# New instruction orders, earlier gathers and accumulated maxima in a sparse graph layer on 8 cores

## What was changed

The lists of all engines are put in new orders. VectorE sweeps 10, 10, 12 and 10 tiles of the four pieces where it swept 6, 10, 16 and 8, and begins with the first piece; ScalarE sweeps the rest. The first gather is issued after one normalised tile and before the other three. ScalarE normalises tiles 0, 5, 7 and 10 (before: 4, 6, 10). Running maxima by `tensor_tensor` into `hi_max`, and the reduction of `hi_max`, are replaced by three `tensor_scalar` instructions with an accumulated maximum. The reciprocals of the last two groups are issued apart from `row_result`. The number of `keep_awake` matmuls falls from 64 to 57.

```diff
-BY_DVE = (6, 10, 16, 8)
+BY_DVE = (10, 10, 12, 10)
+MAXIMA = ((0, 2), (2, 4), (4, 6))
@@ TensorE
         keep_awake(pe, 14)
         bases(0)
-        keep_awake(pe, 23)
-        w_sum_all()
+        keep_awake(pe, 9)
         indices(0, 0)
         indices(0, 1)
-        keep_awake(pe, 10)
+        keep_awake(pe, 4)
+        w_sum_all()
+        keep_awake(pe, 8)
         transposes(0)
         transposes(1)
-        keep_awake(pe, 10)
+        keep_awake(pe, 15)
         transposes(2)
+        keep_awake(pe, 4)
         transposes(3)
-        keep_awake(pe, 3)
+        keep_awake(pe, 2)
+        bases(1)
+        keep_awake(pe, 1)
         products(0)
-        keep_awake(pe, 3)
-        bases(1)
         products(1)
-        keep_awake(pe, 1)
+        indices(1, 0)
+        indices(1, 1)
         products(2)
         products(3)
-        indices(1, 0)
-        indices(1, 1)
...
@@ ScalarE
         w_deviation()
+        normalise(0)
         deviations(1)
         scale_weight(0)
+        sweep(2)
         scale_weight(1)
+        sweep(3)
         copy_turned(0)
-        sweep(3)
         copy_turned(1)
+        upper_halves(0)
         scale_products(0)
         scale_products(1)
-        upper_halves(0)
         upper_halves(1)
...
         scale_products(9)
+        row_deviation(0)
         scale_products(10)
         scale_products(11)
-        row_deviation(0)
+        row_above(0)
         row_deviation(1)
-        row_above(0)
         row_above(1)
@@ VectorE
-        def maximum_of_own():
-            dve.wait_ge(hi_ready, 2)
-            dve.tensor_tensor(own_max[:, :], hi_bits[:, columns_of(0)], hi_bits[:, columns_of(1)],
-                              ALU.max).then_inc(own_max_taken, 1)
-
-        def maximum_of_own_halves():
-            dve.wait_ge(own_max_taken, 1)
-            dve.tensor_tensor(hi_max[:, :], own_max[:, 0:ROWS], own_max[:, ROWS:], ALU.max).then_inc(max_taken, 1)
-
-        def maximum(p):
-            dve.wait_ge(hi_ready, p + 1)
-            dve.wait_ge(max_taken, p - 1)
-            dve.tensor_tensor(hi_max[:, :], hi_max[:, :], hi_bits[:, columns_of(p)], ALU.max).then_inc(max_taken, 1)
+        def maximum(n):
+            first, end = MAXIMA[n]
+            pairs = slice(columns_of(first).start, columns_of(end - 1).stop)
+            dve.wait_ge(hi_ready, end)
+            dve.tensor_scalar(hi_seen[:, pairs], hi_bits[:, pairs], 0.0, None, ALU.max, ALU.max,
+                              accum_out=extremes[:, 4 + n:5 + n]).then_inc(max_taken, 1)
...
-            dve.wait_ge(max_taken, TILES // 2 - 1)
-            step(dve.tensor_reduce(extremes[:, 2:3], hi_max[:, :], AX.X, ALU.max))
+            dve.wait_ge(max_taken, len(MAXIMA))
...
+        last_sweep = sweep(0)
         last_sweep = sweep(1)
-        last_sweep = sweep(0)
...
         lanes_of(0, 0, placed)
+        lanes_of(0, 1, placed)
         turned_at0 = turns_of(0, placed)
-        lanes_of(0, 1, placed)
+        nodes_of(0, turned_at0)
         statistics(0)
         statistics(1)
         aggregate(0)
-        nodes_of(0, turned_at0)
...
-        coefficients(1)
         index_of(0)
         last_sweep = sweep(2)
+        coefficients(1)
         clip(0)
         last_sweep = sweep(3)
...
         row_sum(2)
+        need_of_general()
         row_statistics(2)
+        row_aggregate(2)
+        row_above(2)
         row_sum(3)
-        row_aggregate(2)
         row_statistics(3)
-        row_above(2)
         row_aggregate(3)
+        scaled = row_scale(2)
         row_above(3)
-        row_result(2)
-        row_result(3)
+        row_result(2, scaled)
+        scaled = row_scale(3)
+        row_result(3, scaled)
@@ GpSimd
         normalise(1)
-        normalise(0)
+        gather(0)
+        normalise(2)
         normalise(3)
-        normalise(2)
         clip(1)
-        gather(0)
         gather(1)
         gather(2)
         gather(3)
         gather(4)
         gather(5)
-        normalise(5)
+        normalise(4)
         gather(6)
-        normalise(7)
+        normalise(6)
         gather(7)
```

More of the change, by code:

```diff
@@ L181, in fast_program @@
     hi_bits = hi[:, :].bitcast(U16)
-    own_max, hi_max = sb("own_max", [P, 2 * ROWS], U16), sb("hi_max", [P, ROWS], U16)
+    hi_seen = sb("hi_seen", [P, G * ROWS + SLOTS * PART], U16)
     w_sb, w_int, w_seen = sb("w_sb", [P, FT, F]), sb("w_int", [P, FT, F], I8), sb("w_seen", [P, 4, 2 * F])
@@ L216, in fast_program @@
     index = sb("index", [P, SLOTS], U32)
-    extremes, amax, over = sb("extremes", [P, 5]), sb("amax", [P, 1]), sb("over", [P, 1])
+    extremes, amax, over = sb("extremes", [P, 4 + len(MAXIMA)]), sb("amax", [P, 1]), sb("over", [P, 1])
     par_landed, par_spread = sem("par_landed"), sem("par_spread")
@@ L233, in fast_program @@
     sr_ready, support_ready = sem("sr_ready"), sem("support_ready")
-    hi_ready, lo_ready, own_max_taken, max_taken = sem("hi_ready"), sem("lo_ready"), sem("own_max"), sem("max_taken")
+    hi_ready, lo_ready, max_taken = sem("hi_ready"), sem("lo_ready"), sem("max_taken")
     counts_ready, base_ready, base_read = sem("counts"), sem("base"), sem("base_read")
@@ L403, in tensor_fast @@
         bases(0)
-        keep_awake(pe, 23)
-        w_sum_all()
+        keep_awake(pe, 9)
         indices(0, 0)
         indices(0, 1)
-        keep_awake(pe, 10)
+        keep_awake(pe, 4)
+        w_sum_all()
+        keep_awake(pe, 8)
         transposes(0)
         transposes(1)
-        keep_awake(pe, 10)
+        keep_awake(pe, 15)
         transposes(2)
+        keep_awake(pe, 4)
         transposes(3)
-        keep_awake(pe, 3)
+        keep_awake(pe, 2)
+        bases(1)
+        keep_awake(pe, 1)
         products(0)
-        keep_awake(pe, 3)
-        bases(1)
         products(1)
-        keep_awake(pe, 1)
+        indices(1, 0)
+        indices(1, 1)
         products(2)
         products(3)
-        indices(1, 0)
-        indices(1, 1)
[L424 to L427, removed]
+        sums(0, 3, lo)
         sums(0, 0, lo)
         sums(0, 0, hi)
[L430 to L441, removed]
+        sums(0, 2, hi)
         sums(1, 1, hi)
         sums(1, 2, hi)
-        sums(2, 1, hi)
+        sums(1, 3, lo)
+        sums(0, 1, hi)
+        sums(0, 2, lo)
+        sums(3, 0, hi)
         sums(2, 3, hi)
+        sums(1, 2, lo)
+        sums(3, 1, hi)
+        sums(1, 1, lo)
+        sums(1, 3, hi)
+        sums(0, 3, hi)
         transposes(4)
         transposes(5)
+        sums(1, 0, hi)
         sums(1, 0, lo)
[L449 to L453, removed]
+        sums(3, 3, hi)
+        sums(2, 0, hi)
+        sums(0, 1, lo)
+        sums(2, 1, hi)
+        sums(2, 2, hi)
         products(4)
@@ L456, in tensor_fast @@
         transposes(7)
+        sums(2, 1, lo)
+        sums(3, 1, lo)
         products(5)
-        sums(3, 3, lo)
-        sums(3, 1, lo)
-        sums(2, 0, lo)
+        sums(3, 2, hi)
+        sums(3, 0, lo)
         products(6)
         products(7)
-        sums(5, 1, hi)
[L464 to L480, removed]
+        sums(2, 0, lo)
+        sums(5, 0, hi)
+        sums(4, 1, lo)
+        sums(4, 0, lo)
+        transposes(8)
+        sums(4, 1, hi)
+        transposes(9)
+        sums(7, 1, hi)
+        sums(6, 0, hi)
+        sums(5, 1, lo)
+        sums(4, 0, hi)
+        sums(7, 0, hi)
+        sums(5, 0, lo)
+        sums(7, 0, lo)
+        sums(6, 0, lo)
+        products(8)
+        transposes(10)
+        sums(6, 1, lo)
+        transposes(11)
+        products(9)
+        sums(7, 1, lo)
+        sums(5, 1, hi)
         sums(6, 1, hi)
-        products(8)
-        products(9)
-        sums(6, 1, lo)
         products(10)
         products(11)
-        flag_sum()
+        sums(8, 3, lo)
         sums(8, 2, hi)
-        sums(9, 2, lo)
         sums(9, 2, hi)
         sums(3, 2, lo)
+        sums(9, 2, lo)
         sums(8, 2, lo)
-        sums(9, 3, lo)
[L494 to L504, removed]
+        sums(2, 2, lo)
+        sums(11, 2, lo)
+        sums(10, 2, hi)
+        sums(10, 2, lo)
+        sums(11, 2, hi)
+        flag_sum()
+        sums(3, 3, lo)
+        sums(10, 3, lo)
+        sums(9, 3, hi)
+        sums(8, 3, hi)
+        sums(10, 3, hi)
+        sums(11, 3, hi)
+        sums(11, 3, lo)
+        sums(2, 3, lo)
+        sums(9, 3, lo)
     def scalar_fast(act):
@@ L578, in scalar_fast @@
         sweep(1)
+        w_sum(0)
         w_square_sum(0)
-        w_sum(0)
         w_sum(1)
@@ L598, in scalar_fast @@
         upper_halves(2)
-        normalise(4)
-        upper_halves(3)
+        normalise(5)
         deviations(3)
         copy_turned(2)
-        normalise(6)
+        normalise(7)
+        upper_halves(3)
         scale_products(4)
         copy_turned(3)
+        deviations(4)
         scale_products(5)
-        deviations(4)
         upper_halves(4)
@@ L612, in scalar_fast @@
         upper_halves(5)
+        copy_turned(4)
         normalise(10)
-        copy_turned(4)
+        scale_products(8)
```

(57 more changed lines are left out.)

## The computation

```python
h = relu(layernorm(x))
q = round(min(h / a, 1) * 15)                       # 4-bit activations
wq = clip(round-to-int((w - mean(w)) / std(w) ...)) # 4-bit weight
support = round(min(relu(q @ wq * scale), 1) * 15)
x1 = x + (adj @ support) * out_scale
h1 = relu(layernorm(x1))
out = x1 + aggregator_factor @ h1                   # h1 itself on the fast path
```

## The kernel as it stood

| what | value |
|---|---|
| median of 3 runs | 65.24 us |
| profiled execution, its own time | 64.9 us |
| span of its slowest core (core 0) | 63.1 us |
| spans of the 8 cores | 60.8 to 63.1 us |
| busy: TensorE, VectorE, ScalarE, GpSimd | 44.5, 48.0, 38.1, 26.6 us |
| granted TensorE clock, mean by core | 0.934 to 0.977 |

### Profiler output for the unedited kernel

How to read it: one execution, slowest core, us unless ns; L and a number is a source line. 1 busy time by engine, 2 the same in 40 slices (tenths; PEclk the granted TensorE clock), 3 DMA queues, 4 the chain that set the end, 5 groups by cost and what they waited for, 6 DMA issues and landing times.

```text
span 63.1 us, 1083 instructions; the slowest of 8 cores (60.8 to 63.1 us)
## 1 busy us (share of the span) xinstructions
PE 44.5 (70%) x294; PEld 25.6 (41%) x294; DVE 48.0 (76%) x132; ACT 38.1 (60%) x84; POOL 26.6 (42%) x53
## 2 busy tenths in 40 slices
PE   0300298039999996699999999998999999950000
PEld 0300163027689894342944444643464433410000
DVE  1750000989987999979879999979899999799910
ACT  0800297699421699969921897898589865913000
POOL 5877800000008196968618688800960000293000
PEclk9999999999999999999999999999999999999955
DMA  0789999999999995157952773620000000004462
GB/s 0 156 275 240 289 270 317 296 376 278 247 313 313 305 380 234 47 130 214 300 187 35 222 214 77 206 70 0 0 0 0 0 0 0 0 5 165 183 261 82
DMA packets 2523, 10.55 MB, mean 167 GB/s; under 512 B 429, under 2 KB 429, under 8 KB 2130
## 3 DMA queue, kind: packets, MB, share of 16 engines
q1 hardware_dynamic: 1872, 7.87, 40.0%
q0 software_dynamic: 640, 2.59, 14.0%
q10 hardware_dynamic: 2, 0.00, 0.0%
HBM read 9.96 MB, written 1.05 MB: 174 GB/s over the span
## 4 chain that ended last, share of the span: by engine, by line
DVE 37%; DMA 25%; PE 23%; issue 8%; ACT 1%; SPq 1%; DVEq 0%
DMA scan<-adj_scan 15%; DMA late_in<-nodes,index 9%; PE psum L317 8%; DVE heaviest L688 6%; PE psum L338 6%; DVE x_bn L646 6%; PE psum L357 4%; DVE hi_max L683 3%; DVE o_bn L795 3%; PE psum L379 3%; DVE x L790 2%; DVE support L663 2%; DVE x_lin L657 2%; DVE index L748 2%; DVE res L820 1%
## 5 line engine op out<-in xcount | busy, mean ns | idle before, releaser
L317 PE MATMUL psum<-ones,ident 128*128 128x256 f16 x64 | 12.0, 357 | 4.6 <-DMA scan<-adj_scan 4.6
L338 PE MATMUL psum<-wq,xqT 128*128 128x512 f16 x48 | 11.7, 379 | 1.0 <-DVE wq L773 1.0
L688 DVE TENSOR_REDUCE heaviest<-scan 128x10 f32<-128x1280 uint32 (+3 forms) x4 | 5.8, 1481 | 6.9 <-DMA scan<-adj_scan 6.9
L317 PEld LDWEIGHTS psum<-ones,ident 128*128 128x128 f16 x64 | 7.7, 125 | 7.4 <-DMA scan<-adj_scan 4.6
L357 PE MATMUL psum<-support,lo 128*128 128x512 f16 x32 | 10.0, 379 | 0.3
L357 PE MATMUL psum<-support,hi 128*128 128x512 f16 x32 | 9.9, 381 | 0.3 <-DVE support L663 0.3
L519 ACT ACTIVATE sr<-psum,sc 128x512 uint16<-128x512 f32 x12 | 8.1, 685 | 2.1 <-PE psum L338 1.4
L947 POOL DMA_INDIRECT late_in<-nodes,index x6 | 7.1, 1190 | 3.3 <-DVE index L748 1.9
L935 POOL TENSOR_SCALAR zq<-x_in,x_lin 128x512 uint8<-128x512 f32 x4 | 3.0, 771 | 12.6 <-DVE x_lin L657 12.6
L525 ACT ACTIVATE scan_sink<-scan 128x128 bf16<-128x128 uint32 x16 | 4.7, 296 | 5.0 <-DMA scan<-adj_scan 5.0
L338 PEld LDWEIGHTS psum<-wq,xqT 128*128 128x128 f16 x48 | 4.2, 97 | 6.3 <-ACT xqT L511 1.8
(11 more groups left out here) (107 smaller groups left out, 79.8 us busy)
## 6 DMA issues: line engine op xcount, KB each, us to landing
scan<-adj_scan SPq DMA_DIRECT2D x2, 1024.0 KB, 11.9
scan<-adj_scan SPq DMA_DIRECT2D x2, 768.0 KB, 14.5
w_sb<-weight SPq DMA_DIRECT2D x2, 512.0 KB, 11.2
x_in<-own_x SPq DMA_DIRECT2D x2, 512.0 KB, 12.9
adj_in<-own_adj SPq DMA_DIRECT2D x1, 1024.0 KB, 21.3
out<-res SPq DMA_DIRECT2D x4, 256.0 KB, 2.4
late_in<-nodes,index POOLq DMA_INDIRECT x8, 4.2
par_row<-scalars ACTq DMA_DIRECT2D x1, 0.0 KB
```

Source lines behind the costliest of these rows:

```text
L317: pe.matmul(keep_ps, ident[:, :], ones[:, :].bitcast(F16), start=True, stop=True)
L338: mm = pe.matmul(psum[:, I_BANK + i % 2, :], xqT[:, p % 2, i % 2 * FT + c, :], wq[:, c, :], start=(c == 0), stop=(c == FT - 1))
L688: return mark(dve.tensor_reduce(heaviest[:, tiles], scan_words[:, tiles, :], AX.X, ALU.max))
```

## Measured

The kernel now needs 5.3% more time.

The changed kernel takes 68.19 us (median of 4 runs, 67.76 to 68.67) beside 65.10 us for the kernel before on the same chip: 1.053 times as long, 95% interval 1.044 to 1.062. The profiled execution took 67.76 us; the spans of its cores are 63.6 to 66.0 us. The slowest is core 1.

A forecast was written before the change was run, and what follows sets the result against it. TensorE, almost gap-free from first product to last sum, was taken as the bound: 65.24 - 0.8 (TensorE ends sooner) - 0.5 (tail) = 63.9 us, with 0.1 us kept back 64.0 us, range 62.7 to 65.8.

The forecast's parts named there:

- TensorE has almost no gap, so only TensorE counts; VectorE is nearly as full.: First product to last sum: TensorE busy 12.55 of 13.00 us in the last stretch, VectorE 12.24; earlier supply counts only through TensorE.
- The four idle matmuls behind the first product: On TensorE, four idle matmuls behind the first product go, saving 0.4 us.
- TensorE's gaps: Between first product and last sum, nearer supply removes most of TensorE's 0.6 us of gaps.
- The maxima are neutral: 4.7 us for 4.1 us.: On VectorE, new maxima over 4096 columns take about 4.7 us against roughly 4.1 us removed; TensorE still bounds.
- The first list 1 us earlier, the second 1.5 us.: In front, the first node list comes about 1 us earlier; the second, complete at 32.7 us before, 1.5 us earlier.
- The first product at 25.7 to 26.1 us.: TensorE's first product, waiting for the transposed tile and clipped weight halves, starts at 25.7 to 26.1 us, not earlier.
- Group 2's subtraction and aggregate leave the tail, 0.5 us.: Behind the last sum, group 2's subtraction (0.39 us), its aggregate and a reciprocal's wait go, about 0.5 us.
- The rival: With 9 idle matmuls in front, first products and sums run slower, losing 3 us: 66.8 us; slower by over 1%: 0.15.

## Afterwards

### Why the prediction was wrong

The prediction was 64.0 us, 1.9% below the 65.24 us of before; the kernel took 68.19 us beside 65.10 us, 5.3% more.

The main cause: VectorE's list behind the second node list, on which TensorE waits. `bound_support(4)`, which the last sums need, ends 20.75 us after that list where it ended after 18.60 us, and TensorE, idle for 0.35 us in all between its first product and its last sum before, is now idle for 1.6 us (means of the cores). The last sum ends 2.4 us later in the span, at 57.40 us for 54.96 us.

Two runs show that this is enough by itself. With nothing but the new maxima put into the kernel before, in the places that they have in the changed kernel, the last sum ended 25.5 us after the second list on the four cores that kept the full clock; it was 22.9 us before, and 25.2 us on the six cores of the changed kernel that kept it. And with the front put back as before in the changed kernel, the first product started 1.15 us sooner and the last sum ended at the same 57.40 us, so the late first product is not what makes the changed kernel late.

Undoing VectorE's list does not win the end back, because two other limits lie right below it. With VectorE's list of before in the changed kernel, the last sum ended only 0.5 us sooner, counted from the second list: TensorE's own last product was then the later one by 0.8 us, as its first sum had begun 0.85 us after that list and not 0.95 us before it. And VectorE's last result came 29.8 us after the list, no sooner than in the changed kernel (29.4; 27.15 before), since VectorE then waited 1.1 us for a small step of ScalarE, which ScalarE's new order puts behind a larger one (0.7 us in the changed kernel, 0.01 us before). No run undid all three at once, so that they make up the whole loss together is not shown.

Besides, the flag is written late: 0.7 us on the stores.

Step by step:

- **"TensorE has almost no gap, so only TensorE counts; VectorE is nearly as full."** This is the step that failed. VectorE's 12.24 of 13.00 us busy was read as a remark and not as a second limit. The four idle matmuls behind the first product did go, but TensorE's gaps, of which most were to go (0.6 us on core 0, 0.35 us on the mean of the cores), became 1.6 us. In the kernel before, the two engines reach the last product and `bound_support(4)` about 0.1 us apart, so work put in front of one instruction of VectorE counts in full. Busy shares don't tell that; the place of each wait does.
- **"The maxima are neutral: 4.7 us for 4.1 us."** The sizes were near: 4.7 us in all on every core (2.25, 1.21 and 1.21 us), for 4.45 us removed. Their place was not looked at. The first stands ahead of the coefficients of tiles 6 and 7 and of `lower_halves(1)`, which ends 9.0 us after the second list instead of 4.9 us (7.0 us with the new maxima alone in the kernel before; the rest comes with its own new place behind those coefficients). In that kernel TensorE was idle for 2.9 us, and the time was 70.02 us (68.61 to 70.43) beside 66.01 us. Moved behind the coefficients instead, in the changed kernel, the maxima made it 71.06 us: TensorE then waited 2.6 us for `bound_support(4)`, 3.4 us at half the clock followed on five of the eight cores, and nothing was won.
- **The order of the row sums was not read at all.** `row_sum(1)` stands ahead of `bound_support(4)` now, 0.6 us with 0.1 us of an aggregate. With the old maxima in the changed kernel the last product ended 0.7 us sooner, and TensorE waited 0.8 us for `bound_support(4)`; with `row_sum(1)` put behind it besides, `bound_support(4)` ended 0.8 us sooner.
- **"The first list 1 us earlier, the second 1.5 us."** Measured: 0.6 and 0.16 us on the mean of the cores. Sweeping in the new order won 0.4 us for `find(1)`; the scan of the counts then took 0.86 us and not 0.22 us beside GpSimd's clip of the weight, on all cores, and two products no longer covered the time that VectorE needs for the list (TensorE waits 0.5 us for it there).
- **"The first product at 25.7 to 26.1 us."** It starts 1.26 us later than before on the mean. It waits for `bases(1)`, which now stands ahead of it, and for tiles 2 and 3, whose coefficients stand behind a sweep of 1.7 us and whose normalising stands behind a gather. The forecast allowed for no change to 0.4 us; the size was missed. It was off the path as long as VectorE was later.
- **"Group 2's subtraction and aggregate leave the tail, 0.5 us."** Right: from the last sum to the last result it is 3.84 us, 4.24 us before. But the tail has another end. All stores wait for the flag, and the flag was moved behind three more VectorE steps and eleven of the last sums: first store 3.4 us behind it, four stores at once, and 3.48 us from the last result to the end instead of 2.80 us. With the flag alone put early, the stores took 2.97 us, and the time was 67.43 us, 1.020 of before.
- **The rival: fewer idle matmuls in front, so TensorE at half the clock in its first products and sums, 3 us lost, 66.8 us** (its terms, 65.24 - 0.8 - 0.5 + 3, give 66.9)**.** It happened, at a lower price, and on cores 0 and 6 only (on five cores in the run with the flag alone put early): their granted clock was at half for 3.4 us around the first sums (products of tiles 2 and 3 at up to 0.4 us a matmul), the first sum came 0.8 to 1.5 us later against the first product than on the others, and the last sum 26.7 and 26.0 us after the second list for 25.2 us. It was not the main cause: the other six cores, core 1 as the slowest among them, lose 2.3 us against the kernel before at full clock. It did not occur on any core with the front as before. The same fall of the clock in the middle made the kernel before with the new maxima, and the changed kernel with its maxima moved back, worse than was expected of them.

Open is how the 1.5 us that `bound_support(4)` was still late with maxima and row sum undone divides (20.05 us for 18.60 us after the list): the traces show `lower_halves(1)` at 1.48 us for 1.29 us and one `bound_support` at 0.70 us for 0.41 us beside GpSimd, and 1.7 us of idle time of VectorE for 0.65 us, of which waits that ScalarE ends are 0.9 us for 0.2 us, but no run took them apart. Nor did a run show what the first product alone costs once VectorE is out of the way.

### What to carry to other kernels

When two engines are both nearly full, find the instruction where each waits for the other and compare how late each is there; a change has to make both lists shorter, and work of one piece put ahead of such an instruction counts in full. A flag or branch that gates the stores belongs as early as its inputs allow: the time from it to the first store is a price paid in the tail, and late stores leave together. The length of a piece of work does not tell its price: three large maxima of 4.7 us in place of small ones of 4.45 us moved the last sum of the kernel before by 2.6 us at full clock. Whether the size of the pieces or their place counts more was not taken apart.

### What the hardware showed

- The accumulated maximum by `tensor_scalar` takes 1.1 to 1.2 ns a column of 16-bit data (2.25 us for 2048, 1.21 us for 1024), while the plain `tensor_scalar` of `bound_support` takes 0.41 us for 1024 columns. The Trainium skill, "SBUF — State Buffer", section "Who interferes with whom", leaves the form that writes out its accumulator out of those that can run in a two-port mode; the rows agree.
- The old maximum of 1024 columns took 1.24 us in the kernel before, beside GpSimd's normalising of a tile (0.77 us), and 0.68 us in the changed kernel with the old maxima, at another moment. A price read from a row can hold a wait for another engine.
- A single wait of TensorE of 2.3 to 2.6 us was followed by 3.2 to 3.4 us at a granted clock of 0.5, 1.2 for 2.4 GHz, on four and on five of the eight cores; on the others, with the same wait, the clock stayed at 1.00. The waits of 0.85 and 0.54 us in the changed kernel were not followed by a fall.
- From the flag, written by VectorE, to the first store behind it, it was 3.4 to 3.5 us in every kernel here (means of the cores).
